# Four token groups of 10, 10, 8 and 4 tiles in a routed expert stage, its routing steps spread over every second slot tile, and TensorE's address loads behind the transposes

## The chip, the core and the metric

The kernel runs on one core of a Trainium2 chip. The time is device time in microseconds (us) of one execution; lower is better. One further execution was profiled, and all rows below come from it.

## What is computed

A two-layer transformer block over 4 batches of 1024 tokens with 256 features, in float32: cross attention and a gated feed-forward layer with quantised weights, then cross attention with 16 heads over 77 keys, then a layer of eight experts. The change touches the last of them, and what runs beside it:

```python
def _L1_ffn_ref(x, W, b, Wg, bg):                     # x: (4, 1024, 256), E = 8, K = 2
    gate_logits = (jnp.einsum('bsd,ed->bse', x, Wg) + bg) / TEMP
    gate_scores = jax.nn.softmax(gate_logits, axis=-1)
    topk_scores, topk_idx = jax.lax.top_k(gate_scores, K)
    expert_outputs = jnp.einsum('bsd,eod->bseo', x, W) + b
    selected = jnp.take_along_axis(expert_outputs, topk_idx[..., None], axis=2)
    return jnp.sum(selected * topk_scores[..., None], axis=2)
...
x = x + _L1_xattn_ref(_layernorm(x, axis=-1), ctx_768, ...)
x = x + _L1_ffn_ref(_layernorm(x, axis=-1), L1_ffn_W, L1_ffn_b, L1_ffn_Wg, L1_ffn_bg)
```

## The kernel before

The 4096 tokens are 32 tiles of 128 (NT). Each token goes to two of the eight experts. Instead of computing all experts for all tokens, the kernel sorts the rows: it cuts the token tiles into four groups (`GROUPS`, L39), ranks the rows of a group by expert, writes each normalised row to two slots in a scratch in memory, so that a slot tile of 128 rows belongs to one expert, multiplies slot tile by slot tile, writes the results back to memory and fetches for each token its two result rows. A group of n token tiles needs 2n + 7 slot tiles (`SLOTS`), since each expert may leave one tile partly filled; together there are NST = 92.

The routing of a token tile is spread over steps, one `t` per call of `Routing`'s methods. At step t, VectorE (`choices`) takes statistics of tile t - 3, normalises tile t - 5 and adds the bias to the logits of tile t - 7; TensorE (`turn`, `logits`) transposes tile t - 6 and multiplies tile t - 7 by the gate; ScalarE (`copies`) copies the transpose; GpSimd (`rsqrts`) does the inverse square root. Four steps after a group's last tile has its logits, its selection runs on VectorE in four parts, at steps last + 8 to last + 11, some 35 small dependent instructions: top two, one-hot vectors, then, behind a set of rank products on TensorE (`ranks`, at last + 10), slot numbers and the expert of each slot tile. Steps up to 33 run inside the loop of the second attention (`attention1`, one step per token tile). Steps 34 to 42 (`STEP0` = 34) run beside the first slot tiles, in `moe`.

Sending rows is GpSimd's: two indirect transfers per token tile (`send`, L1911), from steps in a table (`SEND`), at most 1 or 2 tiles per step, beginning 11 steps after the group's last tile; what has no place up to step 34 (tiles `tail` to 31, 17 to 31 before) is sent at the start of `moe`. A row has been stored to memory by SyncE (`store`) and read back (`reload`, or `reload_rest` for the last ones) before that.

`moe` has a loop over the 92 slot tiles on each engine. For slot tile i:

- SyncE loads chunks of four slot tiles three chunks ahead (`load`), stores a finished unit of four results (`store`), and sends finished token tiles to the output (`leave`).
- TensorE multiplies slot tile i by its expert (`product`, six matmuls, L2925), reads the address of the expert of slot tile i + 3 from memory into a register (`chosen`, L2893), transposes slot tile i + 3 (`turn`, L2912), and does its part of the routing step.
- ScalarE copies the transpose of slot tile i + 2 (L2950). VectorE takes its remainder (`low`, L2967), reads its own copy of the address (L2893), adds the bias to the result of slot tile i (`result`, L2980), does its part of the routing step, and in every second turn from 50 on combines token tile (i - 50) / 2 from the fetched rows (`combine`, L2986 and L2989).
- GpSimd, behind the last two `rsqrts`, sends the remaining token tiles in order, and then fetches the result rows, token tile by token tile, two indirect transfers each (`fetch`, L3023). Ahead of the first tile of a group it waits until all stored units of the group have landed; ahead of tile 8 until all sends have landed; and a fetch of tile t waits for the combine of tile t - 14.

The loops are in `finish` set behind those of the attention stage. The order on each engine is the order in the source; between engines there are semaphores.

Of the kernel before, what the change touches and what calls it, by code (L numbers as in the profile page):

```python
# [22 lines left out]
NT = B * SEQ // P  # L23
# [12 lines left out]
EPS = 1e-5  # L36
FI = 768
NE = 8
GROUPS = (8, 10, 8, 6)  # L39
NG = len(GROUPS)  # L40
START = [sum(GROUPS[:g]) for g in range(NG)]
GROUP = [g for g in range(NG) for _ in range(GROUPS[g])]
# [2 lines left out]
NST = sum(SLOTS)  # L45
# [2742 lines left out]
def moe(nc, sem, att, rt, xs, xt, fold, c, s_back, out):  # L2788
# [5 lines left out]
    def s(name):  # L2794
        return sem("m_" + name)

    NXIN, NH, NY = 3, 3, 3
    AHEAD = 3
    STEP0 = NT + 2
# [6 lines left out]
    SLOT_GROUP = [g for g in range(NG) for _ in range(SLOTS[g])]  # L2806
    tail = rt.tail
    COMBINE = {50 + 2 * t: t for t in range(NT)}
    s_xin = [s(f"xin{i}") for i in range(NXIN)]
    s_out, s_stored = s("out"), [s(f"stored{i}") for i in range(NY)]  # L2810
    s_T, s_xh, s_xl, s_E, s_y = s("T"), s("xh"), s("xl"), s("E"), s("y")
# [4 lines left out]
    with ExitStack() as st:  # L2816
# [17 lines left out]
        def sync(sp):  # L2834
# [28 lines left out]
                for n in rt.SEND.get(t + 6, ()):  # L2863
                    rt.reload(sp, n)
            for i in range(NST):
                if STEP0 + i - 5 < NT:
                    rt.store(sp, STEP0 + i - 5)
                if i == 0:
                    for t in range(tail, tail + rt.NR):
                        rt.reload(sp, t)  # L2870
                if i == 1:
                    rt.reload_rest(sp, 0)
                if i == 8:
                    rt.reload_rest(sp, 1)
                while ahead < len(CHUNKS) and i + AHEAD >= CHUNK_END[ahead - NXIN]:
                    load(ahead)
                    ahead += 1
                u, j = UNIT_OF[i]
                if UNIT_END[u] == i + 1:
                    store(u)  # L2880
                if i - 1 in COMBINE:
                    leave(COMBINE[i - 1])
                    left += 1
# [4 lines left out]
        def chosen(eng, engine, i):  # L2888

            g = SLOT_GROUP[i]  # L2890
            if i == FIRST_SLOT[g]:
                eng.wait_ge(rt.s_slot, 2 * g + 2)
            return nc.values_load(  # L2893
                rt.expert[0:1, i:i + 1], engines=[engine], min_val=0, max_val=(NE - 1) * D,
                skip_runtime_bounds_check_because="the minimum with the last expert is taken on the chip")

        def tensor(pe):
# [35 lines left out]
            for i in range(NST):  # L2933
                product(i)
                if i + AHEAD < NST:
                    where[i + AHEAD] = chosen(pe, mybir.EngineType.PE, i + AHEAD)
                if i + AHEAD < NST:
                    turn(i + AHEAD)
                rt.logits(pe, STEP0 + i)
                rt.turn(pe, STEP0 + i)  # L2940
                yield

        def scalar(act):
            def high(i):
                if i >= NST:
                    return
                act.wait_ge(s_T, i + 1)
                if i >= NH:
                    act.wait_ge(s_E, i - NH + 1)
                act.copy(xh[i % NH][:].rearrange("p k n -> p (k n)"), T[i % len(T)]).then_inc(s_xh, 1)  # L2950

            high(0)
            high(1)
            yield
            for i in range(NST):
                high(i + 2)
                rt.copies(act, STEP0 + i)
                yield

        def vector(dve):  # L2960
# [35 lines left out]
            for i in range(NST):  # L2996
                low(i + 2)
                if i + 2 < NST:
                    where[i + 2] = chosen(dve, mybir.EngineType.DVE, i + 2)
                result(i)  # L3000
                rt.choices(dve, STEP0 + i)
                if i in COMBINE:
                    combine(COMBINE[i])
                    done += 1
                yield
# [59 lines left out]
```

## Time and profile before

| | |
|---|---|
| three timed runs | 1109.72 us median, 1100.67 to 1110.23 |
| the profiled execution's own time | 1103.99 us |
| its span, first to last instruction | 1102.3 us |
| TensorE (PE) | 984.3 us busy, 89% |
| VectorE (DVE) | 886.7 us busy, 80% |
| ScalarE (ACT) | 703.7 us busy, 64% |
| GpSimd (POOL) | 504.8 us busy, 46% |
| mean granted TensorE clock | 0.939 of full speed |

The last part of the span, in which the change lies, has the second attention up to about 937 us, the slot tiles from 937.8 to about 1076.5 us, and a tail to 1102.3 us. A busy share is a mean over stages with different limits; what the end waits for has to be read from the chain of waits and from the timelines of the engines.

### The profile page before, as it was taken

Reading aid. Unit: us, or ns where it says so; the run is one execution under the profiler, and the core shown is the slowest. Engines: PE = TensorE matmul, PEld = TensorE weight load, DVE = VectorE, ACT = ScalarE, POOL = GpSimd, SP = SyncE. Lnnn points to the kernel's source line nnn. Section 1 sums busy time; section 2 is a strip of 40 time slices with the busy share of each in tenths; the row PEclk is TensorE's granted clock in tenths of the full one; section 3 lists DMA queues with packets and bytes.
Section 4 is the critical chain, followed back from the end, with each engine's and each line's share of the span. In section 5 each row is a group of like instructions: output and inputs, shape, how many; then the busy total and the mean of one; then the engine's idle time right before and its main releaser. Section 6 shows DMA issues by size and latency. Waiting matters only on the chain. (4 is left out here: it accounts for less than half of the span.)

```text
span 1102.3 us, 21282 instructions
## 1 busy us (share of the span) xinstructions
PE 984.3 (89%) x6478; PEld 847.9 (77%) x6478; DVE 886.7 (80%) x2244; ACT 703.7 (64%) x2235; POOL 504.8 (46%) x538
## 2 busy tenths in 40 slices
PE   7999999998799888789699999999999998789880
PEld 5877878887588666444599899999989997677770
DVE  6699999887777599988767688878779987766884
ACT  2567777775355789678877798887768774222220
POOL 2245454433000387743001355554358647875655
PEclk8799999999899999788899999999889999689995
DMA  9940000000223378599501410210122114698995
GB/s 290 324 137 2 1 1 2 1 2 1 86 115 142 142 262 292 179 355 350 185 1 54 125 49 11 64 63 19 55 92 77 35 50 143 195 327 295 301 304 179
DMA packets 84667, 146.32 MB, mean 133 GB/s; under 512 B 8400, under 2 KB 59920, under 8 KB 84432
## 3 DMA queue, kind: packets, MB, share of 16 engines
q1 hardware_dynamic: 77039, 127.42, 34.0%
q0 software_dynamic: 6144, 16.79, 4.7%
q8 instruction: 54, 0.88, 0.3%
q10 hardware_dynamic: 1376, 0.79, 0.3%
q14 instruction: 54, 0.43, 0.1%
HBM read 71.32 MB, written 73.65 MB: 132 GB/s over the span
## 5 line engine op out<-in xcount | busy, mean ns | idle before, releaser
L1408 ACT ACTIVATE a_U<-a_ps,a_mx 128x78 f32<-128x78 f32 x512 | 159.9, 378 | 13.6 <-DVE a_mx L1533 7.7
L1408 ACT ACTIVATION_READ_ACCUMULATOR a_U<-a_ps,a_mx 128x1 f32 x512 | 131.5, 258 | 0.0
L1892 POOL TENSOR_TENSOR a_rs<-a_ve,mhalf 128x3 f32<-128x3 f32 (+2 forms) x41 | 36.9, 900 | 166.9 <-DVE a_ve L1604 156.3
L1483 POOL TENSOR_TENSOR a_U<-a_U,a_rc 128x1280 f32<-128x1280 f32 x32 | 74.7, 2333 | 49.3 <-DVE a_rc L1523 49.2
L2950 ACT CAST m_xh<-m_ps 128x256 fp32r<-128x256 f32 x92 | 34.2, 373 | 90.1 <-PE m_ps L2912 89.3
L1533 DVE TENSOR_REDUCE a_mx<-a_ps 128x4 f32<-128x320 f32 x128 | 62.0, 485 | 32.7 <-PE a_ps L1310 32.2
L2611 POOL TENSOR_SCALAR f_sg<-f_sg 128x1024 f32<-128x1024 f32 x24 | 39.1, 1628 | 102.5 <-ACT f_sg L2498 102.0
L1398 ACT CAST a_PT<-a_ps 128x512 fp32r<-128x512 f32 (+1 forms) x96 | 46.4, 518 | 54.8 <-PE a_ps L1329 49.4
L3023 POOL DMA_INDIRECT m_back<-back_scratch,r_slot x64 | 62.0, 968 | 41.9 <-issue 16.8
L985 PEld LDWEIGHTS a_ps<-vals,a_PT 128*128 128x128 f32 x640 | 76.4, 192 | 2.0 <-issue 0.4
L1100 DVE TENSOR_SCALAR a_U<-a_ps 128x320 f32<-128x320 f32 x128 | 59.2, 484 | 22.7 <-PE a_ps L892 12.6
L985 PE MATMUL a_ps<-vals,a_PT 128*128 128x34 f32 (+1 forms) x640 | 74.2, 273 | 0.0
L1061 POOL TENSOR_TENSOR a_xrs<-a_xve,mhalf 128x1 f32<-128x1 f32 x32 | 21.4, 670 | 109.7 <-DVE a_xve L1176 109.7
L1310 PE MATMUL a_ps<-k_high,a_xnT 128*128 128x320 f32 x256 | 67.0, 343 | 2.7 <-ACT a_U L1408 1.9
L1048 ACT ACTIVATE a_U<-a_U,a_mx 128x80 f32<-128x80 f32 x256 | 67.6, 347 | 0.0
L1044 ACT ACTIVATE a_U<-a_U 128x640 f32<-128x640 f32 x32 | 23.6, 737 | 65.8 <-POOL a_U L1069 65.8
L1069 POOL TENSOR_TENSOR a_U<-a_U,a_mx 128x320 f32<-128x320 f32 x64 | 45.7, 717 | 37.0 <-DVE a_mx L1105 37.0
L1310 PE MATMUL a_ps<-k_low,a_xnT 128*128 128x320 f32 x256 | 58.7, 310 | 0.0
L1310 PE MATMUL a_ps<-k_high,a_xnl 128*128 128x320 f32 x256 | 58.7, 310 | 0.0
L1105 DVE TENSOR_REDUCE a_mx<-a_U 128x4 f32<-128x320 f32 x128 | 58.3, 476 | 0.0
L892 PE MATMUL a_ps<-keys,a_qT 64*128 64x320 f32 x256 | 52.6, 488 | 4.7 <-DVE a_U L1100 4.0
L1541 DVE TENSOR_TENSOR a_PTl<-a_ps,a_PT 128x512 fp32r<-128x512 f32 (+1 forms) x96 | 54.0, 592 | 2.1 <-ACT a_PT L1398 2.1
(297 smaller groups left out, 3221.5 us busy)
## 6 DMA issues: line engine op xcount, KB each, us to landing
up_scratch<-f_ub SPq DMA_DIRECT2D x24, 512.0 KB, 3.0
f_ul<-up_scratch SPq DMA_DIRECT2D x24, 512.0 KB, 5.5
back_scratch<-m_ys SPq DMA_DIRECT2D x24, 512.0 KB, 4.6
m_xin<-slot_scratch SPq DMA_DIRECT2D x20, 512.0 KB, 6.0
slot_scratch<-a_zero SPq DMA_DIRECT2D x2, 3072.0 KB, 18.0
key_scratch<-p_keys SPq DMA_DIRECT2D x8, 640.0 KB, 6.6
k_raw<-key_scratch SPq DMA_DIRECT2D x8, 640.0 KB, 5.7
k_raw<-vw_scratch SPq DMA_DIRECT2D x4, 1280.0 KB, 6.5
```

Source lines behind the costliest of these rows:

```text
L892: pe.matmul(S[r][:, 0:QW], qT[a.p][half, m, :], pr.keys[:].rearrange("p b m h k -> p (b m h k)")[half, bass.ds(a.batch * (KT * QW) + m * Q ...
L985: last = pe.matmul(PV[:, h0 * E0:(h0 + nh) * E0], PTs[t.p][:, j, :], pr.vals[:].rearrange("p b s e -> p (b s e)")[:, bass.ds(t.batch * (NS ...
L1048: last = act.activation(v, v, ACT.Exp, bias=mx[nxt.p][:, h:h + 1])
L1100: dve.tensor_scalar(U[a.p][:, g * QW:(g + 1) * QW], S[sb[g]][:, 0:QW], CLAMP, -CLAMP, ALU.min, ALU.max).then_inc(s_clip, 1)
L1105: dve.tensor_reduce(mx[a.p][:, 4 * g:4 * g + 4], U[a.p][:, g * QW:(g + 1) * QW].rearrange("p (h k) -> p h k", k=KP), AX.X, ALU.max, negate ...
L1310: last = pe.matmul(bank(a, g)[:, 0:QW], x_[a.p][:, k, :], k_[a.batch % 2][:, k, g * QW:(g + 1) * QW], start=(n == 0), stop=(n == 3 * KT - 1))
L1398: act.copy(PTs[t.p][:, js[0]:js[-1] + 1, :].rearrange("p j n -> p (j n)"), R[k][:, 0:len(js) * P]).then_inc(s_PTe, 1)
L1408: last = act.activation(U[a.p][:, h * KP:h * KP + NKEY + 1], bank(a, g)[:, (h % 4) * KP:(h % 4) * KP + NKEY + 1], ACT.Exp, bias=mx[a.p][:, ...
L1483: pool.tensor_tensor(heads(U[a.p]), heads(U[a.p]), rc[a.p][:].unsqueeze(2).broadcast_to([P, H, KP]), ALU.mult).then_inc(s_N, 1)
L1533: dve.tensor_reduce(mx[a.p][:, 4 * g:4 * g + 4], bank(a, g)[:, 0:QW].rearrange("p (h k) -> p h k", k=KP), AX.X, ALU.max, negate=True).then ...
L1541: dve.tensor_tensor(PTl[t.p][:, js[0]:js[-1] + 1, :].rearrange("p j n -> p (j n)"), R[k][:, 0:len(js) * P], PTs[t.p][:, js[0]:js[-1] + 1, ...
L3023: pool.indirect_dma_start(out=back[t % NBUF][:, i, :], out_offset=None, in_=yd[g], in_offset=bass.IndirectOffsetOnAxis(ap=rt.slot[:, i, t: ...
```

## The change

The token groups become 10, 10, 8 and 4 tiles instead of 8, 10, 8 and 6. Their slot tiles are then 27, 27, 23 and 15 instead of 23, 27, 23 and 19, together again 92. By the rule of `SEND`, 16 token tiles are sent by step 34 (before: 17), so that 16 to 31 are left for the start of `moe`.

In `moe` a routing step runs with slot tiles 0, 2, 4, ... instead of with each. Steps 34 to 42 end with slot tile 16 instead of 8. The part of group 2's selection that was in step 33 of the attention stage (last + 8, with last = 25) is in step 35 now (last = 27), in `moe`. SyncE's reloads of the last rows move from turns 1 and 8 to turns 2 and 10.

On TensorE, `chosen` and `turn` change places: the address load of slot tile i + 3 is issued behind its transposes.

```diff
-GROUPS = (8, 10, 8, 6)
+GROUPS = (10, 10, 8, 4)
...
+    def routed(i):
+        return [STEP0 + i // 2] if i % 2 == 0 else []
...
             for i in range(NST):
-                if STEP0 + i - 5 < NT:
-                    rt.store(sp, STEP0 + i - 5)
+                for n in routed(i):
+                    if n - 5 < NT:
+                        rt.store(sp, n - 5)
...
-                if i == 1:
+                if i == 2:
                     rt.reload_rest(sp, 0)
-                if i == 8:
+                if i == 10:
                     rt.reload_rest(sp, 1)
...
                 product(i)
                 if i + AHEAD < NST:
+                    turn(i + AHEAD)
                     where[i + AHEAD] = chosen(pe, mybir.EngineType.PE, i + AHEAD)
-                if i + AHEAD < NST:
-                    turn(i + AHEAD)
-                rt.logits(pe, STEP0 + i)
-                rt.turn(pe, STEP0 + i)
+                for n in routed(i):
+                    rt.logits(pe, n)
+                    rt.turn(pe, n)
...
-                rt.copies(act, STEP0 + i)
+                for n in routed(i):
+                    rt.copies(act, n)
...
-                rt.choices(dve, STEP0 + i)
+                for n in routed(i):
+                    rt.choices(dve, n)
```

## Rows read from the trace of the kernel before

**Rows 1.** The page's slices: TensorE's busy tenths in 40 slices of the span

```profile
PE   7999999998799888789699999999999998789880
```

**Rows 2.** The chain that ended last: start us, us, what

```profile
1069.90 0.95 POOL m_back L3023
...
1094.97 2.82 DMA m_back<-back_scratch,r_slot
...
1098.34 0.48 DVE xs L2989
```

**Rows 3.** GpSimd's timeline: start us, us, instruction, [idle before it, and what released it]

```profile
944.77 0.73 POOL L1491 TENSOR_TENSOR xs<-xs,a_yb 128x256 f32<-128x256 f32 x1
...
954.40 1.03 POOL L1911 DMA_INDIRECT slot_scratch<-r_xr,r_slot  x1 [0.18 <-issue]
...
1025.27 0.95 POOL L3023 DMA_INDIRECT m_back<-back_scratch,r_slot  x1 [12.64 <-DMA back_scratch<-m_ys]
...
1058.42 1.09 POOL L3023 DMA_INDIRECT m_back<-back_scratch,r_slot  x1 [7.75 <-DVE xs L2986]
...
1077.55 1.06 POOL L3023 DMA_INDIRECT m_back<-back_scratch,r_slot  x1 [0.30 <-issue]
1081.01 0.95 POOL L3023 DMA_INDIRECT m_back<-back_scratch,r_slot  x1 [2.40 <-DVE xs L2989]
```

**Rows 4.** SyncE's timeline: stores behind slot tiles 49, 72, 76 and 91

```profile
1022.12 0.32 SPq L2850 DMA_DIRECT2D back_scratch<-m_ys  x1
...
1052.17 0.32 SPq L2850 DMA_DIRECT2D back_scratch<-m_ys  x1
...
1057.80 0.32 SPq L2850 DMA_DIRECT2D back_scratch<-m_ys  x1
...
1076.51 0.33 SPq L2850 DMA_DIRECT2D back_scratch<-m_ys  x1
```

**Rows 5.** Stretches: length, busy time of PE, PEld, DVE, ACT, POOL, granted clock, DMA

```profile
943.30:971.11 27.81, 22.40 (x121) 20.64 (x121) 22.27 (x90) 5.42 (x16) 21.95 (x26) 0.69 0.73 241
...
965.00:970.80 5.80, 5.80 (x27) 5.46 (x27) 4.53 (x19) 0.75 (x2) 4.38 (x5) 0.50 0.93 313
```

**Rows 6.** VectorE's waits, 943.3 to 971.1 us: us in total, times, longest

```profile
DVE r_cmp L2028 <- PE a_ps L1856: 1.2, 1, 1.2
DVE m_ys L2980 <- PE m_ps L2925: 1.1, 3, 0.5
DVE m_ys L2980 <- issue: 1.0, 2, 0.6
```

**Rows 7.** TensorE's timeline: first matmuls of slot tiles 8, 9 and 19

```profile
965.40 0.78 PE L2925 MATMUL m_ps<-m_wh,m_xh 128*128 x2
...
967.11 0.78 PE L2925 MATMUL m_ps<-m_wh,m_xh 128*128 x2
...
981.91 0.51 PE L2925 MATMUL m_ps<-m_wh,m_xh 128*128 x2
```

**Rows 8.** Groups by line: TensorE 971 to 1056.6 us; VectorE 971 to 992 us

```profile
L2912 PE MATMUL m_ps<-ident,m_xin 128*128 128x128 f32 x130 | 26.6, 286 | 8.8 <-DVE m_xl L2967 5.9 <-issue 1.8
...
L2980 DVE TENSOR_TENSOR m_ys<-m_ps,m_bias 128x256 f32<-128x256 f32 x17 | 7.2, 424 | 5.3 <-issue 5.1
```

**Rows 9.** Two slot tiles on TensorE's weight side, and their address loads (ns)

```profile
1025.22 0.20 PEld L2912 LDWEIGHTS m_ps<-ident,m_xin 128*128 128x128 f32 x2
...
1026.31 0.20 PEld L2912 LDWEIGHTS m_ps<-ident,m_xin 128*128 128x128 f32 x2
...
L2893 PEldq TENSOR_LOAD <-r_expert x1: 306/306/306, 1025.9 to 1025.9; - x1
...
1053.02 0.20 PEld L2912 LDWEIGHTS m_ps<-ident,m_xin 128*128 128x128 f32 x2 [0.28 <-issue]
...
1054.71 0.20 PEld L2912 LDWEIGHTS m_ps<-ident,m_xin 128*128 128x128 f32 x2 [0.66 <-issue]
...
L2893 PEldq TENSOR_LOAD <-r_expert x1: 898/898/898, 1053.7 to 1053.7; - x1
```

## The prediction, made before the changed kernel was run

> **What bounds the kernel now.** I read the page's slices first, then the chain that ended last, then each engine's timeline over the last 170 us, where all of the change lies. TensorE is busy 90% of nearly every slice but the last one [rows 1], so the body of the kernel is TensorE's and the end is somebody else's. The chain of waits names it: from 1069.90 us on it is GpSimd, one row fetch after another, until the last fetch at 1094.97 us lands 2.82 us later and VectorE combines it; the last combine starts at 1098.34 us and the output store ends the span at 1102.3 us [rows 2]. TensorE's and VectorE's products end at about 1076.5 us, and no later: the last slot tile is stored there [rows 4]. So the end is ordered like this: last slot tile of a token group stored, stored rows landed, GpSimd issues two fetches for each token tile of the group, combine, store.
>
> GpSimd's timeline gives the prices [rows 3]. 16 fetches of group 2 start between 1058.42 and 1077.55 us: 15 spacings, 1.275 us each. 12 of group 3 start between 1081.01 and 1094.97: 11 spacings of 1.27. Sends are the same kind of instruction (a busy 0.96 to 1.03 us and a gap), priced alike; 30 of them follow from 954.40 on. Group 1's fetches run from 1025.27, after 12.64 us of sleep; the 2.4 us before 1081.01 are a sleep too. Each wait ends a while after the store of the group's last slot tile was issued [rows 4]: 1022.12 to 1025.27 is 3.15 us, 1052.17 to 1058.42 is 6.25, 1076.51 to 1081.01 is 4.50. Mean 4.63.
>
> **Part 1, the groups.** 8+10+8+6 becomes 10+10+8+4; the slot tiles 23, 27, 23, 19 become 27, 27, 23, 15. The sum stays 92, the chunks 24, the transfers the same. Group 2 now ends with slot tile 76 instead of 72, and group 3 has 4 token tiles, thus 8 fetches instead of 12. Slot tile 76 already ends a stored unit today, issued at 1057.80 us [rows 4]. With the mean lag group 2's fetches start at 1057.80 + 4.63 = 1062.4. 16 of them fill GpSimd to 1062.4 + 16 x 1.27 = 1082.7, past the moment where group 3 is ready (1081.01), so all 24 run without a break and the last starts at 1062.4 + 23 x 1.27 = 1091.6, against 1094.97: **3.4 us gained**. The two fewer tiles alone would give 4 x 1.27 = 5.1; 1.7 is given back because GpSimd becomes the bound of group 2. With the shortest lag (3.15) the gain is 4.9, with the longest (6.25) it is 1.8. What follows in the tail (landing, combine, store: 7.3 us from 1094.97) is unchanged.
>
> What else this moves: sends left over for the MoE stage are 32 instead of 30 (tiles 16 to 31 instead of 17 to 31), so they end 2.5 us later, at 954.4 + 32 x 1.27 = 995.0. Group 0's 20 fetches then end near 1020.4, and group 1's slot tiles (last: 53) are stored four slot tiles later than 1022.12, near 1027, and landed near 1031: GpSimd still sleeps some 10 us, which is the cover; if sends slipped by more, the slip would arrive at group 1. SyncE's queue: the tail reloads, the two loads of left-over rows (now behind loop turns 2 and 10) and the chunk loads keep their order; the last rows are needed by send 21, at 954.4 + 20 x 1.27 = 980, and turn 10 is passed near 966 (ten slot tiles and six routing steps from 943). Nothing is late there. In the attention stage group 0's selection grows from 64 to 80 elements per instruction and group 3's shrinks from 48 to 32 (26 small instructions each: nothing); group 0's and 1's selection moves by two steps. The number of attention steps with a selection stays the same, less the part that leaves step 33 (below), and GpSimd's 6 sends of steps 29 and 30 go to the steps before and behind. I put 0, and 2 us either way.
>
> **Part 2, a routing step with every second slot tile.** Steps 34 to 42 ran beside slot tiles 0 to 8, and now beside 0, 2, ... 16. The cost is VectorE's. From 943.30 (remainder of slot tile 2) to 971.11 (end of the routing of step 42) it took 27.8 us [rows 5]: 9 slot tiles at two instructions, some 0.75 a pair where they follow each other, are 6.8; its waits in the stretch are 3.3 (TensorE's rank products 1.2, products 1.1, issue 1.0) [rows 6]; so the routing itself is 17.7. Of group 2's selection the first part (seven of about 0.25 to 0.3 us, an estimate from 17.7 us over some 60 such instructions: 2.1 us) was in step 33 and comes into the loop as well. What does this buy at the front? Less than 2.1: step 33 itself stands behind GpSimd, I let it end 1.4 earlier, at 941.9; and step 34 needs row tile 31, whose addition starts on GpSimd at 944.77 and ends at 945.5 [rows 3]. After it come statistics, normalisation and variance, 1.4 us: step 34 ends at 946.9. From there: 17.7 + 2.1, less the 1.2 of step 34's own work and 0.3 for the smaller group 3, is 18.3 us of routing, and 16 slot tiles. A slot tile costs VectorE 0.75 at least, and with the waits for its own address loads (5.1 us "issue" over 17 slot tiles just behind this stretch [rows 8]) up to 1.05; I take 0.95, as half of those waits fell in the routing's shadow before. 946.9 + 18.3 + 15.2 = 980.4. Slot tile 19's product needs the next remainder, 0.42 later: 980.8, against 981.91 [rows 7]: **1.1 us gained**. Ends: with 0.75 a slot tile 4.3 gained; on the other side TensorE. Its slot tiles were 1.71 us apart at the lower level of the clock (965.40 to 967.11 [rows 7]) and 1.09 at the upper [rows 9]; while they ran the granted clock was 0.50 (1.2 of 2.4 GHz), with the mean over the whole stretch 0.69 [rows 5]. All 17 at 1.71 are 29.1, with some 9.5 of logits, transposes and ranks 38.6 from 941: 979.6, as late as VectorE. If both alternate instead of overlapping for 3 us, it is a loss of 2 to 3.
>
> **Part 3, TensorE's address load behind the transposes.** Looks like the main item: TensorE idles before these transposes 8.8 us between 971 and 1056.6 us [rows 8], that is up to slot tile 76. But what does the idle time consist of? A quick slot: transposes at 1025.22, next ones at 1026.31, 1.09 us; the load took 0.306. A slow one: 1053.02 to 1054.71, 1.69 us; the load took 0.898 [rows 9]. Take the load off: 0.78 and 0.79. So a slot tile is 0.79 us of issue plus the load, in both. TensorE's instruction stream is serial: the slow load starts at 1053.7, 0.7 us behind the slot's first transpose weights (1053.02), when by a quick slot's 1.09 only some 0.4 of work is still ahead of the array. Moving the load by two transposes changes neither term of the sum: it makes the idle time appear in front of the product instead of in front of the transposes. The transposes come 0.3 to 0.9 us earlier, but their copy and remainder are wanted three slot tiles later. I put **0**, with 0.05 a slot tile either way (two more instructions in the queue as cover; two address computations of the product that come to lie bare behind the load), 4 us over 76 slot tiles.
>
> The Trainium skill ("TensorE: Matmul & The Clock Gate", specifications table) gives TensorE a 64-deep queue in which weight loads are pulled ahead. By that rule a load would vanish wherever it stands; the two slots of [rows 9] do not show it, as the slow load is seen whole in the spacing. The same skill ("DMA: Bandwidth & Descriptors", latency and other measured facts) puts the floor of such a load at about 0.6 us; the row has 0.306.
>
> **Sum.** 3.4 + 1.1 + 0 = 4.5 us off the span of 1102.3: last fetch at 1090.5, span 1097.8. The profiled execution itself took 1103.99, so 1099.5 in its terms. The three timed runs have a median of 1109.72 (1100.67 to 1110.23), 5.7 above it; in terms of the median it is 1105.2. The spread of the three runs does not let me choose between the two offsets, so I forecast the middle, 1102.4; no change is 1106.9 by the same middle.
>
> **Rivals.** (a) *The load is hidden after all.* Two more queued transposes are enough cover, and the 8.8 us of idle time ahead of slot tile 77 go [rows 8]. GpSimd has room to follow (group 1's fetches would start at about 1023, when its sleep had begun at 1020). 4.5 + 8.8 = 13.3 off: 1093.6. For it: the idle time stands exactly there. Against: the two equal differences of 0.79. (b) *Slower: TensorE and VectorE take turns in the first 17 slot tiles.* The rank products wait for the selection and the selection for the ranks (1.2 us each today [rows 6]), each at the lower clock. Wholly in series it would be 941.9 + 29.1 + 18.9 = 989.9 for slot tile 17, some 992.3 for 19, which was 981.91 [rows 7]: 10.4 later, less 3.4, is 7.0 slower: 1113.9. It decides once more than 11.9 of the 18.9 us are not overlapped (8.5 would give slot tile 19 as today, 3.4 more eat up part 1). Against it: the added slot tile gives each engine work during the other's turn. (c) *Nothing comes out.* Lag 6.25 for group 2 and 2 us lost in the first 17 slot tiles: 1106.9.
>
> **Chances.** Forecast 0.60, (a) 0.15, (b) 0.10, (c) 0.15. About 1% (11 us) is what a measurement can tell from no change here. Faster by over 1%: (a) and the best edge of the forecast, 0.18. Slower by over 1%: the worse part of (b), 0.07. Within 1%: 0.75. Range: from 1092 (a, with a little over) to 1110 (c at the level of the median); it leaves out most of (b).
>
> **What would show it.** Part 1: 24 fetches in a row, 1.27 apart, from about 1061, the last at 1090.5, with no gap of 2.4 before the last eight. Part 2: end of step 42's routing on VectorE near 980 and slot tile 19 within a few us of 981; a granted clock that stays low until then speaks for (b). Part 3: idle time before the transposes gone and the same amount before the products; slots from 20 to 90 still at 0.79 plus the load. The prediction is wrong if slot tiles 20 to 90 run visibly closer than now (65 of them, by 130 transposes, in 85.6 us [rows 8], 1.3 us each), if GpSimd's sends or the attention stage end more than 5 us elsewhere, or if the waits for stored rows are longer than 6.25.

## The result and the profile after

The changed kernel takes 1101.43 us (median of 20 runs, 1096.06 to 1108.94), the kernel before 1107.55 (20 runs beside them): a ratio of 0.9946, 95% interval 0.9926 to 0.9966, or 6.0 us. The forecast was 1102.4. The profiled execution took 1098.09 us with a span of 1096.4, 5.9 under that of before; 1099.5 was forecast for it. So the sum came out nearly right. Several of its terms did not, and that they add up near the measured time is luck, as the rest of this section and the experiments show.

The page's slices of the changed kernel, TensorE and its granted clock: as in [rows 1], TensorE is busy in 80% or more of nearly every slice of the last quarter but the very last ones.

```profile
PE   7999999998799888798699899999999998879880
...
PEclk9999999998699999789899999999999999789995
```

The chain that ended last, changed kernel (start us, us, what), against [rows 2]:

```profile
1071.07 0.95 POOL m_back L3030
...
1089.07 2.92 DMA m_back<-back_scratch,r_slot
...
1092.54 0.48 DVE xs L2995
```

The last fetch starts at 1089.07 instead of 1094.97. What follows it takes 7.3 us in both. So the whole difference of the spans arises ahead of the last fetch. GpSimd's timeline, changed kernel, against [rows 3]:

```profile
941.71 0.73 POOL L1491 TENSOR_TENSOR xs<-xs,a_yb 128x256 f32<-128x256 f32 x1
...
951.48 1.03 POOL L1911 DMA_INDIRECT slot_scratch<-r_xr,r_slot  x1 [0.19 <-issue]
...
990.79 0.96 POOL L1911 DMA_INDIRECT slot_scratch<-r_rest,r_slot  x1 [0.30 <-issue]
993.56 0.99 POOL L3030 DMA_INDIRECT m_back<-back_scratch,r_slot  x1 [1.81 <-DMA back_scratch<-m_ys]
...
1029.39 0.94 POOL L3030 DMA_INDIRECT m_back<-back_scratch,r_slot  x1 [11.04 <-DMA back_scratch<-m_ys]
...
1059.25 0.94 POOL L3030 DMA_INDIRECT m_back<-back_scratch,r_slot  x1 [4.50 <-issue]
...
1080.12 1.08 POOL L3030 DMA_INDIRECT m_back<-back_scratch,r_slot  x1 [0.30 <-issue]
...
1089.07 0.95 POOL L3030 DMA_INDIRECT m_back<-back_scratch,r_slot  x1 [0.30 <-issue]
```

SyncE's timeline, changed kernel: the stores behind slot tiles 53, 76 and 91, against [rows 4]:

```profile
1022.77 0.32 SPq L2854 DMA_DIRECT2D back_scratch<-m_ys  x1
...
1051.79 0.32 SPq L2854 DMA_DIRECT2D back_scratch<-m_ys  x1
...
1070.83 0.33 SPq L2854 DMA_DIRECT2D back_scratch<-m_ys  x1
```

Much of it looks as forecast: there is no gap of 2.4 us ahead of the last fetches, 24 of them run in a row, 32 sends are 1.27 us apart, and GpSimd still sleeps 11 us as cover ahead of group 1. But two things stand out. The addition for row tile 31 is at 941.71, 3.1 us before its old place [rows 3], in a stage where 0 had been put. And slot tile 76 is stored at 1051.79, 6.0 us earlier than before [rows 4], while the fetches that wait for it start only at 1059.25: a lag of 7.46 us where 4.63 had been put.

VectorE's timeline, changed kernel: it waits for that addition, ends the routing with the third row, and gives slot tile 19's result in the last one (983.34 us before).

```profile
942.48 0.43 DVE L1965 BATCH_NORM_STATS2 r_stats<-xs 128x6 f32<-128x256 f32 x1 [2.72 <-POOL xs L1491]
...
976.81 0.16 DVE L2052 TENSOR_SCALAR r_expert<-r_who 1x15 int32<-1x15 f32 x1
...
978.86 0.42 DVE L2986 TENSOR_TENSOR m_ys<-m_ps,m_bias 128x256 f32<-128x256 f32 x1
```

**A ledger that doesn't depend on the start.** Executions differ by several us before the change even begins. GpSimd's product for token tile 16 (L1483, called the product of step 16 here), ahead of which nothing was changed, starts at 759.19 us in the profile before, at 760.19 after, and between 753.6 and 765.4 in the experiments. So I measure four distances from there: F, from that product to the addition for row tile 31 (the attention stage); M, from that addition to the result of slot tile 19 (the start of the slot tiles, with all the routing); B, from the result of slot tile 20 to that of 76 (the body); T, from the result of slot tile 76 to the last fetch (the tail). Between the results of 19 and 20 lie 0.7 to 1.5 us.

| | groups | pace | load behind | F | M | B | T | ratio (95%) |
|---|---|---|---|---|---|---|---|---|
| before | old | 1 | no | 185.58 | 38.57 | 72.97 | 37.61 | |
| after | new | 2 | yes | 181.52 | 37.15 | 71.60 | 37.74 | 0.9946 (0.9926 to 0.9966) |
| e1 | new | 1 | no | 181.25 | 41.30 | 73.83 | 36.43 | 0.9990 (0.9963 to 1.0016) |
| e2 | old | 2 | no | 186.78 | 35.50 | 74.25 | 37.90 | 0.9970 (0.9944 to 0.9996) |
| e3 | new | 2 | no | 181.62 | 36.98 | 72.95 | 37.81 | 0.9951 (0.9931 to 0.9971) |
| e4 | old | 2 | yes | 185.52 | 35.37 | 73.38 | 37.92 | 0.9963 (0.9931 to 0.9995) |
| e5 | 8, 10, 10, 4 | 2 | yes | 187.21 | 36.74 | 73.71 | 41.16 | 0.9992 (0.9973 to 1.0011) |
| e6 | 10, 10, 7, 5 | 2 | yes | 181.70 | 35.87 | 73.89 | 35.21 | 0.9941 (0.9906 to 0.9975) |
| e7, outputs late | new | 2 | yes | 182.26 | 38.11 | 73.33 | 36.14 | 0.9949 (0.9919 to 0.9979) |
| e8, no address load | new | 2 | (none) | 183.54 | 37.93 | 64.25 | 38.59 | 0.9904 (0.9870 to 0.9937) |
| e9, sends later | old | 1 | no | 187.01 | 38.46 | 72.50 | 37.71 | 1.0000 (0.9976 to 1.0024) |
| e10, no late loads | new | 2 | yes | 185.55 | 38.64 | 73.17 | 36.45 | 0.9925 (0.9887 to 0.9964) |
| e11, fewer sends | new | 2 | yes | 179.16 | 34.73 | 73.68 | 39.20 | 0.9923 (0.9897 to 0.9950) |
| e12 | new | 3 | yes | 183.52 | 37.78 | 74.66 | 37.64 | 0.9975 (0.9952 to 0.9997) |

Pace 2 is a routing step at every second slot tile. All distances are in us, differences of start times in each kernel's own profile. The ratio is the kernel's time by that of the kernel before, run beside it. e8 and e10 leave out work that the result needs. From before to after, F gave 4.1 us, M 1.4, the step between 19 and 20 0.2, B 1.4, and T took back 0.1: 6.9, of which 1.0 is gone to the later start, and 5.9 is the difference of the spans.

### The profile page after: what moved, and what is told of

It reads as the page before. It is cut to its first block and busy times, and to the rows that moved or that the text cites. A ratio compares the mean times of both kernels' runs of the same rounds, so it can differ in the third digit from the quotient of the medians.

```text
span 1096.4 us, 21280 instructions
## 1 busy us (share of the span) xinstructions
PE 979.9 (89%) x6478; PEld 842.8 (77%) x6478; DVE 882.2 (80%) x2244; ACT 704.1 (64%) x2235; POOL 505.1 (46%) x538
## 5 line engine op out<-in xcount | busy, mean ns | idle before, releaser
L1892 POOL TENSOR_TENSOR a_rs<-a_ve,mhalf 128x3 f32<-128x3 f32 (+2 forms) x41 | 35.2, 858 | 171.9 <-DVE a_ve L1604 156.7
L2955 ACT CAST m_xh<-m_ps 128x256 fp32r<-128x256 f32 x92 | 34.2, 372 | 98.8 <-PE m_ps L2917 97.7
L1483 POOL TENSOR_TENSOR a_U<-a_U,a_rc 128x1280 f32<-128x1280 f32 x32 | 74.7, 2334 | 42.3 <-DVE a_rc L1523 42.1
L2611 POOL TENSOR_SCALAR f_sg<-f_sg 128x1024 f32<-128x1024 f32 x24 | 34.7, 1446 | 104.5 <-ACT f_sg L2498 104.1
L985 PEld LDWEIGHTS a_ps<-vals,a_PT 128*128 128x128 f32 x640 | 79.5, 199 | 2.1 <-issue 0.4
L985 PE MATMUL a_ps<-vals,a_PT 128*128 128x34 f32 (+1 forms) x640 | 77.2, 279 | 0.0
L2930 PE MATMUL m_ps<-m_wh,m_xh 128*128 x184 | 48.8, 348 | 16.0 <-issue 7.9
```

The costliest lines, as they stand in the source:

```text
L985: last = pe.matmul(PV[:, h0 * E0:(h0 + nh) * E0], PTs[t.p][:, j, :], pr.vals[:].rearrange("p b s e -> p (b s e)")[:, bass.ds(t.batch * (NS ...
L1483: pool.tensor_tensor(heads(U[a.p]), heads(U[a.p]), rc[a.p][:].unsqueeze(2).broadcast_to([P, H, KP]), ALU.mult).then_inc(s_N, 1)
L2930: last = pe.matmul(o_, x_[i % NH][:, k, :], w_[:, k, e], start=(n == 0), stop=(n == 3 * KT - 1))
```

## The experiments

### The three parts, apart and together

e1 is the kernel before with one line changed:

```diff
-GROUPS = (8, 10, 8, 6)
+GROUPS = (10, 10, 8, 4)
```

> The kernel before with the token groups 10, 10, 8, 4 and nothing else of the change. My theory: the groups carry nearly all of the gain. GpSimd's addition for row tile 31 starts about 3 us earlier than the 944.77 us of before (as in the changed kernel, 941.71), because steps 16 to 33 of the attention stage change only with the groups; the last 24 fetches run in a row and the last one starts near 1090, so the span is about 5 us under that of before (1102.3) and the ratio about 0.995. Rival: the attention stage's 3 us come from the routing's new pace or are chance; then the addition stays near 944.8, the last fetch starts near 1092 and the ratio is about 0.997.

e2 is the kernel before with the new pace only (`routed` on all engines, SyncE's reloads at turns 2 and 10):

```diff
-                rt.choices(dve, STEP0 + i)
+                for n in routed(i):
+                    rt.choices(dve, n)
```

> The kernel before with a routing step at every second slot tile (SyncE's two reloads at turns 2 and 10 as in the change), groups 8, 10, 8, 6 and the old order of address load and transposes. My theory: the attention stage is as before (addition for tile 31 at 944.8 +- 1 us); the result of slot tile 19, 983.34 us before, comes 0 to 2 us earlier; the last fetch near 1094 and the ratio 0.998 to 1.001. Rival: the slower pace of the routing is what counts: the slot tiles behind it gain 4 us or more, and the ratio is about 0.996.

e3 is the changed kernel with the old order on TensorE:

```diff
-                    turn(i + AHEAD)
                     where[i + AHEAD] = chosen(pe, mybir.EngineType.PE, i + AHEAD)
+                    turn(i + AHEAD)
```

> The changed kernel with TensorE's address load ahead of the transposes again. My theory: no difference that can be measured from the changed kernel (ratio to before 0.9946 as there, +- 0.002); TensorE's idle time in the slot tiles stands before the transposes again, some 9 to 11 us, and slot tiles 20 to 76 take as long as in the changed kernel (71.6 us). Rival: the load behind the transposes was worth the idle time that stood there; then the kernel loses up to 8 us against the changed one (ratio near 1.002).

e4 is the changed kernel with `GROUPS = (8, 10, 8, 6)`.

> The changed kernel with the token groups 8, 10, 8, 6 again. My theory: the gain is nearly gone: the addition for tile 31 at 944.8 +- 1 us, a gap of about 2 us ahead of the last 12 fetches, the last fetch near 1094, ratio 0.998 to 1.000. Rival: pace and order carry half or more of it, then the ratio is 0.997 or lower with the last fetch at 1091 or earlier.

My theory, that the groups carry nearly all, fell. Alone they give a ratio of 0.999, 1.1 us of 1107.9, not told from nothing. Taken out of the changed kernel they cost 1.9 us (0.9946 to 0.9963). The pace gives 3.3 us alone (0.9970) and 4.3 on top of the groups (0.9990 to 0.9951). The order gives 0.5 us (0.9951 to 0.9946), far inside the intervals. Point estimates all, with intervals of 2 to 4 us each way: both pairs put the pace ahead of the groups, and the intervals are too wide to show that ranking.

The places are told more sharply than the sums. In F the groups count and nothing else: e1 and e3 181.3 and 181.6, e2 and e4 186.8 and 185.5. That much was as my theory had it. But e1's last fetch came at 1092.90 and not near 1090, and e4's ratio, 0.9963, lies on the rival's side (its last fetch, 1095.32, does not, and its gap of 1.9 us ahead of the last 12 fetches was there as expected). In M they take 2.7 us back at the old pace (38.57 to 41.30). In T they give nothing steady: 36.4 to 37.8 with new groups, 37.6 to 37.9 with old ones, where 34.2 had been forecast. In e2 the slot tiles behind the routing gained nothing (B 74.25), against its rival; M gained 3.1, more than the 0 to 2 that I had expected.

**What the pace does in M.** From the addition for row tile 31 to slot tile 19's result: us, busy time and count of each engine, granted clock of TensorE, share of the DMA engines, GB/s. Before:

```profile
944.77:983.34 38.57, 31.58 (x189) 28.39 (x189) 29.09 (x108) 8.33 (x24) 29.96 (x32) 0.80 0.81 271
```

e4, old groups, new pace:

```profile
947.98:983.35 35.37, 29.03 (x190) 25.78 (x190) 27.99 (x108) 8.52 (x25) 27.11 (x29) 0.88 0.84 292
```

e1, new groups, old pace:

```profile
940.08:981.38 41.30, 32.74 (x178) 29.33 (x178) 29.55 (x113) 8.22 (x24) 32.16 (x34) 0.69 0.76 258
```

After:

```profile
941.71:978.86 37.15, 28.82 (x179) 25.57 (x179) 29.02 (x114) 7.95 (x26) 28.91 (x31) 0.85 0.80 282
```

Within each pair the engines do the same work. With the old groups the stretch shrinks by 3.2 us; TensorE's busy time for 189 and 190 matmuls falls by 2.55 and VectorE's for 108 instructions by 1.1. With the new groups it shrinks by 4.15, TensorE's busy time by 3.9 at 178 and 179 matmuls, VectorE's by 0.5. TensorE's matmuls became shorter, and its granted clock was higher, 0.88 after 0.80 and 0.85 after 0.69. Between its two levels of 1.2 and 2.4 GHz that is a different mixture, not a new level. At the old pace one slot tile's matmuls stand beside each routing step, at the new one two.

That the pace gains by the clock fits the size of both pairs, but it is not shown. VectorE's idle time (length less busy time) fell too, by 2.1 and 3.6 us, so that a plain better overlap fits as well. And e3, the changed kernel but for the place of the address load, speaks against the clock as the whole cause:

```profile
945.35:982.33 36.98, 27.63 (x179) 23.46 (x179) 29.03 (x114) 7.89 (x26) 28.76 (x31) 0.94 0.79 280
```

Its clock was 0.94 and TensorE's busy time 1.2 us less than in the changed kernel, yet the stretch is only 0.2 us shorter. e7 and e10, whose programs are the changed kernel's there, had 0.80 and 0.84 and took 38.1 and 38.6 us. So one profile tells M to a us or so, and why the pace gains there stays open between the two readings.

### The order of load and transposes, and the price of the load

TensorE's matmul groups from 971 to 1056.6 us (busy us, mean ns, idle just before them), changed kernel:

```profile
L2930 PE MATMUL m_ps<-m_wh,m_xh 128*128 x132 | 33.6, 336 | 10.6 <-issue 5.7 <-DVE m_xl L2973 4.1 <-DVE m_ys L2986 0.5
...
L2917 PE MATMUL m_ps<-ident,m_xin 128*128 128x128 f32 x132 | 25.1, 272 | 0.0
```

The same stretch of e3:

```profile
L2930 PE MATMUL m_ps<-m_wh,m_xh 128*128 x126 | 32.2, 337 | 2.1 <-DVE m_xl L2973 1.3 <-issue 0.8
L2917 PE MATMUL m_ps<-ident,m_xin 128*128 128x128 f32 x127 | 26.1, 286 | 9.8 <-DVE m_xl L2973 5.8 <-issue 3.8
```

The idle time moved from the transposes to the products, 11.9 us in sum against 10.6. B is 72.5 to 74.3 us in the five kernels with the load ahead and 71.6 to 74.7 in the eight with it behind: no difference. The changed kernel's profile has the shortest B of them all, so its 1.4 us look like chance.

e8 prices the load. With it go the four register instructions per slot tile that make addresses of it for the product (226 of them in the stretch below, 8.6 us in sum), so what it gives is an upper bound for the load:

```diff
+            if engine == mybir.EngineType.PE:
+                return 0
             return nc.values_load(
```

> The changed kernel with TensorE's address load per slot tile left out: every slot tile is multiplied by expert 0's weights (VectorE's own loads stay). It prices the load. By my reading of 0.79 us of issue plus the load, slot tiles 20 to 76, 1.27 us apart, would come to 0.8 to 0.9 us, and the result of slot tile 76 would be 20 us or more nearer to that of 19 than the 72.5 us of the changed kernel. Rival (the DMA engines, 0.88 to 1.02 busy in this stretch, are the bound): 256 KB per slot tile and the fetches leave no room; the distance shrinks by less than 8 us, and waits for loaded rows or stored results take the load's place.

The changed kernel from slot tile 20's result to 76's, columns as above:

```profile
979.73:1051.33 71.60, 64.48 (x451) 54.76 (x451) 54.70 (x138) 21.24 (x57) 45.02 (x48) 1.00 0.93 311
```

e8:

```profile
986.38:1050.63 64.25, 58.71 (x457) 53.75 (x455) 51.86 (x139) 21.27 (x57) 44.64 (x48) 1.00 0.99 343
```

The 56 loads of this stretch take 26.0 us in sum in the changed kernel (0.46 on average), and taking them all away made it 7.4 us shorter (9.4 against the mean B of the seven other kernels with the load behind, 73.7). That is the rival's "less than 8" by the one measure and a little more by the other, and far from 20. So "0.79 us plus the load" is refuted as a price: of a load's length 0.28 to 0.36 at most reaches the end. What holds e8 then? The last two columns suggest the DMA engines, with a share of 0.99 at 343 GB/s, as the rival had it. But its other sign, waits for loaded rows or stored results in the load's place, is missing. TensorE's waits in e8's stretch (us in total, times, longest):

```profile
PE m_ps L2932 <- issue: 2.7, 6, 0.7
...
PE m_ps L2919 <- DMA m_xin<-slot_scratch: 0.7, 1, 0.7
```

TensorE waited once, 0.7 us (its weight side 0.9), for loaded rows, and was busy for 58.71 of the 64.25 us, some 1.05 us a slot tile. So the nearest bound that the trace shows is TensorE's own work, not the DMA engines. Nor is 343 GB/s a ceiling: the changed kernel moved 383 GB/s from 1050 to 1060 us. The Trainium skill ("Trainium Architecture — The Big Picture", key numbers) gives about 360 GB/s per core for the memory; the trace passes it for these 10 us.

### The tail

e5 and e6 change only the groups of the changed kernel, to `(8, 10, 10, 4)` and `(10, 10, 7, 5)`.

> The changed kernel with the groups 8, 10, 10, 4. Group 2 ends with slot tile 76 as in the changed kernel, but has 20 fetches. Theory 1 (GpSimd bounds the end from group 2 on): 28 fetches run in a row and the last starts 4 x 1.27 = 5.1 us later than in the changed kernel, measured from slot tile 76's result: 37.7 + 5.1 = 42.8 us behind it. Rival: GpSimd's chain is not what orders the end; then the distance stays at 38 to 40 us. For the attention stage: no selection part is left in its steps 33, as in the changed kernel, but group 0's selection and sends stand where they stood before. If the missing part in step 33 makes the whole gain there, the distance from step 16's product on GpSimd to the addition for tile 31 is about 181.5 us as in the changed kernel (before: 185.6); if it is the steps' new places, it is nearer to 184.

> The changed kernel with the groups 10, 10, 7, 5: group 2 ends with slot tile 74, two earlier, and has 14 fetches; group 3 has 10. Theory 1 (24 fetches in a row from group 2's landing on): group 2's start 2.6 us earlier, 14 of them take 17.8 us, and group 3's ten start when the last slot tile has landed, 5 us behind its result, so that the last fetch starts 16 to 17 us behind the last result instead of 18.7: about 2 us gained over the changed kernel, ratio about 0.993. Rival: the landing of group 2's last stored rows moves with the traffic and not with the slot tile; then nothing or under 1 us is gained.

GpSimd's timeline of e5, the first and the last fetch of groups 2 and 3:

```profile
1062.16 1.12 POOL L3030 DMA_INDIRECT m_back<-back_scratch,r_slot  x1 [10.33 <-DVE xs L2992]
...
1097.22 0.95 POOL L3030 DMA_INDIRECT m_back<-back_scratch,r_slot  x1 [0.31 <-issue]
```

28 fetches in a row take 35.06 us to the last one's start, 24 in the changed kernel 29.82: 5.2 us for four more, where 5.1 was expected. T grew by only 3.4, to 41.16 where theory 1 had 42.8 and the rival 38 to 40, as e5's lag (1062.16 less the store of slot tile 76 at 1056.51) was 5.65 us instead of 7.46. In e6 the fetches of group 2 waited for slot tile 74, whose store was issued at 1050.18, and started at 1058.99, a lag of 8.8. The longer landing ate only a part of the lead: counted from the result of slot tile 76 the fetches began 5.65 us behind it (1058.99 less 1053.34), in the changed kernel 7.92, so 2.3 of the 2.6 us expected arrived. Again 24 fetches ran in a row, and the last began 15.7 us behind the last slot tile's result (18.7 in the changed kernel) and T was 35.2. The time, 0.9941, can't be told from 0.9946. So the model of the end (24 fetches at GpSimd's pace, from a landing on) holds, and its first term, the lag, is what I had wrong. The prediction had named a wait of more than 6.25 us as a sign against itself; in the changed kernel it was 7.46.

Two runs try to shorten the lag. e7 takes the output stores out of the loop (`leave` only behind the last slot tile):

```diff
-                if i - 1 in COMBINE:
-                    leave(COMBINE[i - 1])
-                    left += 1
```

> The changed kernel with SyncE's output stores of token tiles held back until the last slot tile has been stored. It takes 128 KB in every 2.6 us, about 49 of some 350 GB/s, off the DMA engines between 1017 and 1071 us. Theory 2 (the 7.5 us from group 2's last store to its first fetch are a queue on DMA engines that are 98 to 102% busy there): the distance falls to 5.5 us or less, the last fetch starts 2 us or more earlier, ratio 0.992 to 0.993. Rival: the landing takes what it takes for another reason; then the distance stays at 7 to 8 us and the time does not change (0.9946), or it grows by the output stores that stand at the end.

e10 leaves out the loads of the last six chunks (`LOADED` = 18, and the wait for them counts to the last one loaded):

```diff
+                if n >= LOADED:
+                    return
                 sp.dma_start(xin[n % NXIN][:, 0:size, :],
```

> The changed kernel without the loads of the last six chunks of four slot tiles (slot tiles from 69 on are computed from old rows). It takes six loads of 512 KB off the DMA engines between 1029 and 1053 us, some 120 of 350 GB/s. Theory 2 (the 7.5 us from group 2's last store to its first fetch are a queue on full DMA engines): the distance falls to 5 us or less; the last fetch starts 2.5 us or more nearer to slot tile 76's result than the 37.7 us of the changed kernel, 35 or less. Rival: it stays at 7 to 8 us.

GpSimd's first fetch of group 2, e7 (slot tile 76 stored at 1054.77):

```profile
1060.98 0.95 POOL L3027 DMA_INDIRECT m_back<-back_scratch,r_slot  x1 [5.03 <-issue]
```

e10 (stored at 1052.18), and its window of that time:

```profile
1058.51 0.95 POOL L3033 DMA_INDIRECT m_back<-back_scratch,r_slot  x1 [4.61 <-issue]
```

```profile
1050.00:1060.00 10.00, 8.35 (x59) 7.01 (x59) 8.77 (x24) 2.96 (x8) 4.44 (x5) 1.00 0.77 269
```

Lags of 6.21 and 6.33 us. In the seven kernels with full traffic and slot tile 76 as group 2's end (after, e1, e3, e5, e8, e11, e12) they are 7.46, 6.33, 7.52, 5.65, 8.06, 8.55 and 7.58, mean 7.3. So less traffic helps by 1 us, on average and within the scatter; "5 us or less" was missed, and theory 2 is at best a part of the cause. In the time neither differs measurably from the changed kernel (0.9949 and 0.9925). The semaphore events of the stores say where it holds (us from a store's issue to its last sixteenth landed):

| store issued near | 1033 | 1038 | 1043 | 1049 | 1052 (slot tile 76) | 1057 | 1062 |
|---|---|---|---|---|---|---|---|
| changed kernel | 3.80 | 5.68 | | 5.32 | 6.73 | | 3.01 |
| e10 | 3.64 | 4.62 | 3.17 | 3.10 | 5.59 | 2.65 | 2.84 |

The store of 1049 fell from 5.32 to 3.10 with the DMA share at 0.77. The Trainium skill ("DMA: Bandwidth & Descriptors", latency and other measured facts) says that a lighter load of the memory makes a transfer's fixed cost smaller. The trace agrees in the direction: all five stores with a time in both kernels landed sooner in e10, by 0.2 to 2.2 us. But those behind 1038 and 1052 still took 4.62 and 5.59 us, 1 to 3 us more than their neighbours, and the next one, issued at 1067.39, took 4.10; why is open. One difference that no run tests stands in the timelines: the store of slot tile 76, a group's last, is issued 3.4 us behind the one before it, most others some 5; in e6 the group's last store followed by 0.9 us and took 8.09 to land. The store behind 1038 does not fit that. GpSimd woke 0.7 us behind the landing in both kernels.

### The attention stage

e9 delays group 1's sends by two steps in the kernel before; e11 thins them out in the changed one:

```diff
-                if t < NT and step >= START[GROUP[t]] + GROUPS[GROUP[t]] + 11:
+                if t < NT and step >= START[GROUP[t]] + GROUPS[GROUP[t]] + 11 + 2 * GROUP[t]:
```

```diff
-            for _ in range(1 + step % 2):
+            for _ in range(1 + (step % 2 if step < 30 else 0)):
```

> The kernel before, with group 1's sends beginning at step 31 instead of 29, as they do in the changed kernel (three token tiles fewer are sent in the attention stage, three more at the start of the MoE stage; nothing else). Theory A: the attention stage's 4.1 us (185.5 to 187.2 us from GpSimd's product of step 16 to its addition for tile 31 with 8 tiles in group 0, 181.2 to 181.6 with 10) come from these sends on GpSimd; then this kernel takes 182 us there. Theory B: they come from the steps of the selection on VectorE; then it stays at 185 us or more. Either way the sends of the MoE stage grow by 6 x 1.27 = 7.6 us, which the sleep of 12.6 us ahead of group 1's fetches covers, so the end moves with the attention stage only: A ratio 0.997, B 1.000.

> The changed kernel with one token tile of group 1 sent per step at steps 31 to 34, so 14 instead of 16 in the attention stage. By theory A the attention stage ends 1 to 2 us earlier still (180 us from GpSimd's product of step 16 to the addition for tile 31, 181.5 in the changed kernel) and the sleep ahead of group 1's fetches covers the four further sends (5.1 of 11 us): ratio 0.993. By theory B nothing changes (0.9946).

The two ends of F on GpSimd's timeline. Before (the second is in [rows 3]):

```profile
759.19 2.33 POOL L1483 TENSOR_TENSOR a_U<-a_U,a_rc 128x1280 f32<-128x1280 f32 x1 [1.23 <-DVE a_rc L1523]
```

e9, whose product of step 31 is between them:

```profile
758.47 2.33 POOL L1483 TENSOR_TENSOR a_U<-a_U,a_rc 128x1280 f32<-128x1280 f32 x1 [1.23 <-DVE a_rc L1523]
...
919.50 2.33 POOL L1483 TENSOR_TENSOR a_U<-a_U,a_rc 128x1280 f32<-128x1280 f32 x1 [0.40 <-DVE a_rc L1523]
...
945.48 0.73 POOL L1491 TENSOR_TENSOR xs<-xs,a_yb 128x256 f32<-128x256 f32 x1
```

e5:

```profile
757.73 2.33 POOL L1483 TENSOR_TENSOR a_U<-a_U,a_rc 128x1280 f32<-128x1280 f32 x1 [1.23 <-DVE a_rc L1523]
...
944.94 0.73 POOL L1491 TENSOR_TENSOR xs<-xs,a_yb 128x256 f32<-128x256 f32 x1
```

e11:

```profile
763.96 2.33 POOL L1483 TENSOR_TENSOR a_U<-a_U,a_rc 128x1280 f32<-128x1280 f32 x1 [1.22 <-DVE a_rc L1523]
...
943.12 0.72 POOL L1491 TENSOR_TENSOR xs<-xs,a_yb 128x256 f32<-128x256 f32 x1
```

Taking three token tiles' sends off the stage changed nothing (e9: 187.01, time 1.000). Theory A, that these sends carry the gain, falls for e9. But see where e9 lost it: step 31's product came 161.0 us behind step 16's, 3.1 less than before (923.29 - 759.19 = 164.1), and the last stretch to the addition then took 26.0 us instead of 21.5.

Where the gain arises is told by the addition for token tile 29, two steps ahead of the last. Before, after, e5 and e9:

```profile
932.84 0.74 POOL L1491 TENSOR_TENSOR xs<-xs,a_yb 128x256 f32<-128x256 f32 x1
```

```profile
929.73 0.72 POOL L1491 TENSOR_TENSOR xs<-xs,a_yb 128x256 f32<-128x256 f32 x1
```

```profile
933.07 0.74 POOL L1491 TENSOR_TENSOR xs<-xs,a_yb 128x256 f32<-128x256 f32 x1
```

```profile
933.55 0.73 POOL L1491 TENSOR_TENSOR xs<-xs,a_yb 128x256 f32<-128x256 f32 x1
```

From there to the last addition it is 11.9 to 12.0 us in all four, with a part of group 2's selection in step 33 (before, e9) or without it (after, e5). So that part, alone the difference between e5 and before in this stage, is worth nothing, and the whole 4.1 us are there by tile 29: 173.65 us behind the product of step 16 before, 169.54 after, 175.3 in e5, 175.1 in e9. What the changed kernel has there and neither e5 nor e9 has is the move of group 0's and group 1's selection by two steps, with group 0's sends. By this elimination the moves make the gain, alone or with the six sends taken from steps 29 and 30; which steps win, and why, no run isolates. e11 is another matter: to tile 29 it takes what the changed kernel does (169.4), and its two sends fewer in step 31 shorten the rest to 9.8 us. Its F of 179.16 is what theory A had expected of it (180): in these last steps GpSimd's sends do hold the stage.

One more caution: kernels whose programs are the same there scatter. With the new groups' first 20 tiles (after, e1, e3, e6, e7, e8, e10, e12) F is 181.3 to 183.5 and once 185.55, mean 182.6; with the old groups (before, e2, e4) it is 185.5 to 186.8, mean 186.0. So the 4.1 us of the pair are 3.4 by the means. M takes 1.6 to 2.7 of them back, which is why e1 shows next to nothing.

e11 is the fastest kernel that leaves nothing out: 1100.57 us, 0.9923 (0.9897 to 0.9950) against 0.9946 (0.9926 to 0.9966). The intervals overlap; it is the better guess, not a shown gain.

### A slower pace still

```diff
-        return [STEP0 + i // 2] if i % 2 == 0 else []
+        return [STEP0 + i // 3] if i % 3 == 0 else []
```

> The changed kernel with a routing step at every third slot tile, so that the routing ends with slot tile 24. Theory C: the pace gains because the slot tiles between the steps keep TensorE busy and its granted clock up while VectorE has the selection; with every third it is up at least as much as with every second (mean 0.85 to 0.94 from the addition for tile 31 to slot tile 19's result, before 0.80), and slot tile 24's result is within 1 us of the changed kernel's, or earlier; but the last four token tiles' slots are known only near 985 us, 5 us after GpSimd wants them, which its 11 us of sleep cover: ratio 0.994 to 0.996. Rival: what counts is only that each step's instructions have work beside them, and one slot tile more per step adds VectorE's own waits at the end; then slot tile 24 comes 2 us or more later and the ratio is 0.997 or more.

Neither theory is met. Slot tile 24's result comes 43.65 us behind the addition, 43.53 in the changed kernel: not later, and not earlier; the clock over that stretch is 0.87 in both. The time is 0.9975 (0.9952 to 0.9997), as the rival had it, 3 us worse than the changed kernel with intervals that overlap. Nothing in M or T holds 3 us; B is 74.66, the longest of all and 1 us above the others' mean, and F 183.52, where the program is the changed kernel's. GpSimd's sends did end late, 1006.73 instead of 990.79 us (8.7 later when counted from the addition), and its first fetch of group 1 still started 7.0 us behind slot tile 53's result, as in the changed kernel, so the cover was enough. A third slot tile per step adds no gain; where its 3 us go, if they are real, is open.

## Why the prediction was right, and where it was not

The time (1101.43 against 1102.4) and the range held. The sum of 4.5 us against 6.0 measured hides terms that were wrong and in part cancelled: nothing in the tail where 3.4 stood, 4.1 in the attention stage where 0 stood. That they nearly make up for each other is luck.

**Part 1, the tail: 3.4 us forecast, nothing measured** (T 37.61 before, and 36.4 to 39.2 in the five kernels with groups 10, 10, 8, 4 and full traffic but for e8; 34.2 forecast). The failed step is the lag: "With the mean lag group 2's fetches start at 1057.80 + 4.63". The mean was over three groups at different places. [rows 3, 4] had 6.25 for group 2 itself, the row nearest to what was asked, and it measured 7.46 after and 7.3 on average. Another 0.6 us went because the 24 fetches were 1.297 apart, not 1.27. The structure held: 24 in a row, GpSimd as the bound, 1.3 us per fetch (e5).

**Part 1, the attention stage: "I put 0, and 2 us either way", 4.1 measured in the pair of profiles, 3.4 by the means.** The failed step is the term put at 0: I had looked at sizes and counts of the moved instructions and not at which steps of the stage they leave. The selection part that leaves step 33, for which part 2 let that step end 1.4 us earlier, is worth nothing (e5). The moves of group 0's and 1's selection by two steps, which I had put at nothing, are what is left as the cause, with the six sends of steps 29 and 30; no run shows them alone.

**Part 2: 1.1 us forecast, 1.4 measured for M.** Counted from the addition for row tile 31, the total and its two parts came out near. The working had 1.8 us that the groups bring in (2.1 come in, group 3 is 0.3 smaller), which leaves 2.9 for the pace. The groups cost 2.7 us at the old pace and 1.6 at the new: the first part of group 2's selection, which ran ahead of the addition before, now comes behind it, while VectorE stands idle for 2.72 us ahead of it. The pace gives 3.1 to 4.3. What failed is the assumption that VectorE alone sets this stretch and TensorE's matmuls keep their length: TensorE's busy time fell by 2.6 to 3.9 us at the same matmuls. They were 1.71 us a slot tile at the lower level of the clock [rows 7] and 1.09 at the upper [rows 9], and both numbers stood in my working only as a bound. How much of the gain is the clock's is not shown (e3). Rival (b) did not come: M got shorter.

**Part 3: 0 forecast, 0 to 0.5 us measured.** The idle time moved to the products just as forecast. But the reason given, that a slot tile is 0.79 us plus its load, was read off two slot tiles and is wrong as a price (e8): 26.0 us of loads are worth 7.4 to 9.4 at most. Rival (a) is out too: behind the transposes the load's idle time was still there, 10.6 us.

**Rival (c)**, nothing comes out, is excluded by the interval, although one of its two assumptions, a long lag for group 2, came true and worse.

## What to carry to other kernels

Take a lag from the place where it will be used and not as a mean over places: stores of one size landed here 2.65 to 6.73 us after issue within one stretch of 30 us. Where a serial helper task is mixed into TensorE's work, count TensorE's time at both levels of its clock beside the overlap. Before an idle time is priced as a sum of "work plus stall", take the stall away in one run; here little more than a third of it came back at most. And when a gain seems to arise at the end of a stage, look at a common instruction a few steps earlier: here it was all there already.

## What the runs showed of the hardware

- With TensorE's address loads gone the DMA engines ran at 0.99 of their time and 343 GB/s for 64 us, and TensorE waited for loaded rows only once, for 0.7 us. A share of 0.99 was no ceiling of the rate: at 1.02 the changed kernel moved 383 GB/s for 10 us.
- TensorE's address loads took 0.29 to 1.05 us (median 0.308) from slot tile 20 to 76 of the changed kernel, and at most 0.28 to 0.36 of its length reaches the slot tiles' period (7.4 and 9.4 of 26.0 us, with the register instructions that use it).
- Stores of one shape, 512 KB, issued within 30 us of each other, landed 3.01 to 6.73 us after issue in the changed kernel and 2.65 to 5.59 in e10; two of seven stayed slow there (4.62 and 5.59 us) although the DMA share had fallen to 0.77 (1050 to 1060 us).
- Kernels whose instructions are the same up to there reached GpSimd's product of step 16 up to 11.8 us apart (753.6 to 765.4 us), twice the effect under study. Distances from a late common point were needed to see it.
